# Two first-layer expert chunks moved into the last attention block, one second-layer chunk moved out of it

## The chip, the core and the metric

The kernel runs on one core of a Trainium2 chip. The core has five engines with queues of their own: TensorE (PE) for matrix products and transposes, VectorE (DVE), ScalarE (ACT) for copies, exponentials and Gelus, GpSimd (POOL), and SyncE (SP), which issues most DMAs. They meet only at semaphores. The metric is device time in microseconds (us), from the first to the last instruction and what lies around it, as the median of several executions.

## The reference, cut to what matters

One transformer layer on 16 batches of 512 tokens of 128 numbers, all float32:

```
x = x + attention(layernorm(x))      # 16 heads, blocks of 64 keys
x = x + experts(layernorm(x))        # 4 experts, 2 chosen per token
attention: each block of 64 queries sees its own block of keys and the
           block whose mean key scores best with its mean query
experts:   h = gelu(x @ w1[e] + b1[e]);  y[e] = h @ w2[e] + b2[e]
           out = sum of gate * (y[e] - constant[e] + constants), top 2 by x @ wr + br
```

## The kernel before

Batches b = 0 to 15 are a software pipeline. While the attention of batch b runs in eight blocks (m = 0 to 7), TensorE fills its gaps with the second expert layer of batch b-2 and with the projections of batch b+1; after block 7 comes a stretch, here called the burst, with the first expert layer of batch b-1. The order on each engine is written out by hand: one function per engine issues that engine's instructions in program order, and each instruction waits for counted semaphores.

A block m on TensorE is: `weighted` of the block before (16 products of exponentials and values, L346), `row_max` (L326, transposes that VectorE reduces to `nmax`), `scores` of the block after (L310), `shift` (L335, subtracts the maximum, needs `nmax`), fillers, `values` (L319). ScalarE takes the exponential of a block (L913) when `shift` is done, and `weighted` needs that.

Every second block, a pair of blocks is finished: ScalarE copies the pair's output out of PSUM (`o_copy`, L921), TensorE turns it (`o_rows`, L353), VectorE divides, TensorE turns it back (`o_columns`, L360), ScalarE copies (`attT`, L928), TensorE projects (`o_project`, L365), VectorE adds (L689). The fourth and last pair of a batch is finished inside the burst.

A first-layer chunk is `c_up(b-1, k)`, k = 0 to 15: three matmuls (L259, L260, L261) into a half of one of the two score banks, then a Gelu on ScalarE (L949). Four halves are used in turn, so chunk k waits for the Gelu of chunk k-4; from k = 13 on only two are, since the other bank takes the next batch's first scores. Chunk 13 waits for the Gelu of chunk 11. Behind chunk 13 stands `begin(b+1)`: `scores` and `values` of the next batch's block 0. These scores wait for Gelu 12 and for a DMA, the transfer `kv<-kv_chosen` (L1132) that brings the chosen key blocks. It is the last of a chain (POOL's gather, a store, a load on SP's queue) that begins in block 6.

A second-layer chunk is `c_down(b-2, n)`, n = 0 to 15 (L403, two records each in the trace). Two go into each block. After every fourth, VectorE multiplies by the gates (`c_gated`, L757), POOL adds (`c_sum`, L1049); after the last, TensorE turns the sum (`c_turn`, L419) and VectorE adds it (`c_add`, L764).

In the burst of the kernel before, `o_rows` stands behind chunk 1, `o_columns` behind 3, `o_project` behind 5, `c_turn` behind 8. ScalarE's order there is exponential of block 7, `attT` copy of the third pair, `o_copy` of the fourth pair, then Gelus 0 to 15 with one load of the Gelu table ahead of Gelu 0 and the `attT` copy behind Gelu 3.

Of the kernel before, what the change touches and what calls it, by code (L numbers as in the profile page):

```python
# [21 lines left out]
M = N // BS  # L22
T = N // P
SCALE = HD ** -0.5
EPS = 1e-5
E, HID = 4, 512
# [36 lines left out]
def layer(nc, x, wqkv_t, wproj_t, proj_b, w1, b1_t, w2, b2, wr, br, ident, head_sum,  # L63
          head_one, block_rank, row_mine, row_base, lane_base, expert_before, expert_rows, own_block, head_mask,
          query_rows, key_rows, out):
    with ExitStack() as ctx:
# [149 lines left out]
        UPS = E * C  # L216
# [40 lines left out]
        def tensor(pe):  # L257
# [104 lines left out]
            def o_project(b, pair):  # L362
                was = bank_v.next("proj", b, pair)
                pe.wait_ge(bank_v.free, was)
                pe.matmul(v_ps[:, 0:P], attT[:], wproj[:], start=True, stop=True).then_inc(bank_v.full, 1)  # L365

            def c_columns(b):
                pe.wait_ge(xn2_done, b + 1)
                columns(b, "xn2T", xn2)
# [26 lines left out]
            def c_down(b, n, bank="y"):  # L396
                (of, dst), e, c = banks[bank], n // C, n % C
                if c == 0:
                    was = of.next("down", b, e)
                    if was:  # L400
                        pe.wait_ge(of.free, was)
                pe.wait_ge(gelued, UPS * b + n + 1)
                ins = pe.matmul(dst[:], w2s[:, n, :], hid[:, n, :], start=(c == 0), stop=(c == C - 1))  # L403
                if c == C - 1:
                    ins.then_inc(of.full, 1)
# [58 lines left out]
            for b in range(B):  # L464
                for m in range(M):
                    if m >= 1 and b >= 2:
                        weighted(b, m - 1)
                    row_max(b, m)
                    if m >= 1 and b < 2:
                        weighted(b, m - 1)  # L470
                    edge = m in (0, M - 1)
                    if b >= 2 and edge:
                        c_down(b - 2, 2 * m)
                    if m + 1 < M:
                        scores(b, m + 1)
                    shift(b, m)
                    if b == 0 and m >= 3 or b == 1 and m not in (2, 3, 4):
                        keep_busy(5)
                    if b >= 1 and m == 0:
                        c_columns(b - 1)  # L480
                    if b >= 1 and m == 1:
                        c_route(b - 1, (2, 3))
                    if m in (3, 5, 7):
                        o_columns(b, (m - 3) // 2)
                    if m in (4, 6):
                        o_project(b, (m - 4) // 2)
                    if b >= 2 and not edge:
                        c_down(b - 2, 2 * m)
                    if m in (2, 4, 6):
                        o_rows(b, (m - 2) // 2)  # L490
                    if b >= 2:
                        c_down(b - 2, 2 * m + 1)
                    if m + 1 < M:
                        values(b, m + 1)
                    if b >= 1 and m == 0:
                        c_route(b - 1, (0, 1))
                    if b + 1 < B:
                        if b >= 1 and m == 1:
                            a_columns(b + 1)
                        if m in stages(b)[:3]:  # L500
                            project(b + 1, "qkv"[stages(b).index(m)])
                        if m == stages(b)[3]:
                            a_products(b + 1)
                    if b == 0 and m >= 5:
                        (bias_out, bias_sum, bias_columns)[m - 5]()
                    if b >= 1 and m == 6:
                        c_gates(b - 1)
                weighted(b, M - 1)
                o_project(b, T - 2)
                for k in range(UPS):  # L510
                    if b >= 1:
                        c_up(b - 1, k)
                    if k == 1:
                        o_rows(b, T - 1)
                    if k == 3:
                        o_columns(b, T - 1)
                    if k == 5:
                        o_project(b, T - 1)
                    if k == 8 and b >= 2:
                        c_turn(b - 2)  # L520
                    if k == (UP_SPREAD if b >= 1 else 0) and b + 1 < B:
                        begin(b + 1)
            b = B - 1
# [31 lines left out]
        def vector(v):  # L555
# [253 lines left out]
            for b in range(B):  # L809
                for m in range(M):  # L810
                    row_max(b, m)
                    if b + 1 < B:
                        q_at, k_at, _, products_at = stages(b)
                        if b >= 1 and m == 0:
                            a_stats(b + 1)
                        if b >= 1 and m == 1:
                            a_rows(b + 1)
                        if m == q_at + 1:
                            q_total = a_q_sum(b + 1)
                            a_q_parts(b + 1)  # L820
                        if m == k_at + 1:
                            k_total = a_k(b + 1)
                        if m == products_at:
                            a_qk(max(q_total, k_total))
                        if m == products_at + 1:
                            tied = a_select(b + 1)
                    if b == 0 and m == 6:
                        bias_out()
                    if b == 0 and m == 7:
                        bias_sum()  # L830
                    if b >= 1:
                        if m == 1:
                            c_route(b - 1)
                        if m == 2:
                            ranked = c_logits(b - 1)
                    if m + 1 < M:
                        block_max(b, m + 1)
                    if m in (4, 6):
                        o_project(b, (m - 4) // 2)
                    if m in (2, 4, 6):  # L840
                        o_rows(b, (m - 2) // 2)
                    if b >= 2 and m % 2:
                        c_gated(b - 2, m // 2)
                    if b == 0 and m == 2:
                        bias_masked()
                    if b >= 1 and b + 1 < B and m == 1:
                        a_columns(b + 1)
                    if b >= 1 and m == 3:
                        c_gates(b - 1, ranked)
                    if b >= 1 and m == 5:  # L850
                        c_split(b - 1)
                    if b >= 1 and m == 6:
                        c_gates_turned(b - 1)
                o_project(b, T - 2)
                if b == 0 and b + 1 < B:
                    block_max(b + 1, 0)
                o_rows(b, T - 1)
                o_project(b, T - 1)
                c_stats(b)
                c_rows(b)  # L860
                if b >= 2:
                    c_add(b - 2)
                if b >= 1 and b + 1 < B:
                    block_max(b + 1, 0)
            b = B - 1
# [20 lines left out]
        def scalar(act):  # L886
# [76 lines left out]
            for b in range(B):  # L963
                for m in range(M):
                    if m in (2, 4, 6):
                        o_copy(b, (m - 2) // 2)
                    shift_exp(b, m)
                    if b >= 1 and m == 0:
                        c_columns(b - 1)
                    if m in (3, 5, 7):  # L970
                        o_columns(b, (m - 3) // 2)
                    if m + 1 < M:
                        values(b, m + 1)
                    if b >= 1 and m == 2:
                        c_logits(b - 1)
                    if b + 1 < B:
                        if b >= 1 and m == 1:
                            a_columns(b + 1)
                        if m == stages(b)[2]:
                            a_v(b + 1)  # L980
                if b == 0:
                    act.wait_ge(bank_y.full, bank_y.at["bias_columns", 0])
                    act.copy(mT[:], y_ps[:, 0:E]).then_inc(bank_y.free, 1)
                o_copy(b, T - 1)
                for k in range(UPS):
                    if b >= 1:
                        c_up(b - 1, k)
                    if k == 3:
                        o_columns(b, T - 1)
                    if k == (UP_SPREAD if b >= 1 else 0) and b + 1 < B:  # L990
                        values(b + 1, 0)
# [536 lines left out]
```

## Time and profile before

| | us |
|---|---|
| median of 3 executions | 943.72 (943.45 to 947.8) |
| the profiled execution | 946.72 |
| its span, first to last instruction | 945.0 |
| one batch in the steady part | 54.3, and more where a DMA is waited for |

The profile has a page of totals and views of the trace behind it. A row of the timeline gives the start, the time until the last record's end, engine, line, operation, what is written from what, the count, and, in brackets, how long the engine was idle before it and who released it. Matmuls overlap, so the cost of one is read from its start to the start of the next, not from its length. PEld is TensorE's weight load.

### The profile page before, as it was taken

To read this page: it belongs to the slowest core of one execution; us is meant where nothing else is said; L and a number is where in the kernel's file an instruction comes from. 1 tells how busy PE (TensorE), PEld (TensorE's weight loads), DVE (VectorE), ACT (ScalarE), POOL (GpSimd) and SP (SyncE) were. 2 spreads that over 40 slices of the span, in tenths; PEclk is the share of its full clock that TensorE was granted. 3 is DMA by queue.
4 is the path that set the end of the run, shared out by engine and by line. 5 is a ranking of instruction groups with operands and counts; after the bars stand their busy time and mean duration, and the time that the engine had idled before them with its cause. 6 is when DMAs were issued, how large, how long until landed. Compare 5 with 4: busy or idle time off the path is not lost.

```text
span 945.0 us, 24244 instructions
## 1 busy us (share of the span) xinstructions
PE 876.3 (93%) x9638; PEld 578.6 (61%) x9638; DVE 555.0 (59%) x1554; ACT 459.4 (49%) x740; POOL 181.9 (19%) x183
## 2 busy tenths in 40 slices
PE   3797899999999999999999999999999999999995
PEld 2475666666657666665656666665756666575662
DVE  7445647475675747566574757567474756736321
ACT  1332463645537363644637364463736455373640
POOL 5601110212121121212111121212112121211111
PEclk8797999999999999999999999999999999999998
DMA  7440442615345260625426062533516153350110
GB/s 208 114 135 20 116 132 58 175 34 152 102 117 142 76 167 23 173 80 139 120 78 181 14 190 60 148 110 90 168 40 184 40 148 97 98 149 2 57 57 14
DMA packets 96022, 99.40 MB, mean 105 GB/s; under 512 B 8969, under 2 KB 82705, under 8 KB 95905
## 3 DMA queue, kind: packets, MB, share of 16 engines
q1 hardware_dynamic: 93168, 85.09, 32.5%
q0 software_dynamic: 2544, 12.58, 4.3%
q8 instruction: 78, 1.28, 0.6%
q14 instruction: 40, 0.32, 0.1%
q10 hardware_dynamic: 192, 0.13, 0.1%
HBM read 48.10 MB, written 28.71 MB: 81 GB/s over the span
## 4 chain that ended last, share of the span: by engine, by line
PE 58%; DVE 15%; issue 10%; DMA 7%; SPq 5%; ACT 3%; POOL 1%; DVEq 0%; POOLq 0%; ACTq 0%
PE y_ps L403 14%; PE s_ps L310 8%; PE o_ps L346 5%; SPq L1120 5%; PE s_ps L259 4%; PE s_ps L261 4%; PE s_ps L260 4%; DVE rmax L661 4%; DMA kv<-kv_chosen 3%; ACT hid L949 2%; PE s_ps L335 2%; DMA selected<-kv_table,index 2%; PE v_ps L319 2%; PE v_ps L326 2%; PE a_ps L376 2%
## 5 line engine op out<-in xcount | busy, mean ns | idle before, releaser
L403 PE MATMUL y_ps<-hid,w2s 128*128 128x512 f32 x480 | 240.8, 602 | 0.0
L913 ACT ACTIVATE prob<-s_ps 128x1024 f32<-128x1024 f32 x128 | 131.1, 1024 | 185.4 <-PE s_ps L335 185.4
L661 DVE TRANSPOSE_TENSOR_REDUCE rmax<-s_ps 128x16 bf16<-128x512 f32 x256 | 168.6, 701 | 58.8 <-PE s_ps L310 58.6
L949 ACT ACTIVATE hid<-s_ps,b1s 128x512 f32<-128x512 f32 x256 | 171.1, 688 | 36.5 <-PE s_ps L261 36.0
L310 PE MATMUL s_ps<-qdiag,kv 64*128 64x512 f32 x768 | 134.7, 456 | 7.2 <-DMA kv<-kv_chosen 4.5
L670 DVE TENSOR_REDUCE nmax<-v_ps 128x64 bf16<-128x256 bf16 x128 | 54.0, 422 | 105.4 <-PE v_ps L326 105.4
L259 PE MATMUL s_ps<-xnhi,w1hi 128*128 128x512 f32 x256 | 112.0, 437 | 1.5
L906 ACT COPY vaug<-v_ps 128x128 f32<-128x128 f32 x128 | 34.0, 265 | 162.1 <-PE v_ps L319 156.2
L1049 POOL TENSOR_TENSOR yT<-yT,gate_cols 128x512 f32<-128x512 f32 x48 | 61.6, 1282 | 259.0 <-DVE gate_cols L757 258.6
L310 PEld LDWEIGHTS s_ps<-qdiag,kv 64*128 64x128 f32 x768 | 85.6, 254 | 34.5 <-ACT hid L949 10.6
L261 PE MATMUL s_ps<-xnhi,w1lo 128*128 128x512 f32 x256 | 101.2, 395 | 0.0
L260 PE MATMUL s_ps<-xnlo,w1hi 128*128 128x512 f32 x256 | 100.6, 393 | 0.0
L403 PEld LDWEIGHTS y_ps<-hid,w2s 128*128 128x128 f32 x480 | 79.3, 196 | 27.2 <-issue 26.1
L346 PEld LDWEIGHTS o_ps<-prob,vaug 128*32 128x32 f32 x4096 | 63.8, 110 | 38.2 <-issue 24.1
L346 PE MATMUL o_ps<-prob,vaug 128*32 128x64 f32 x4096 | 84.1, 223 | 1.5 <-DVE att L680 0.3
L335 PEld LDWEIGHTS s_ps<-nmax,hone 64*128 64x128 bf16 x2048 | 37.6, 96 | 45.6 <-DVE nmax L670 27.9
L319 PEld LDWEIGHTS v_ps<-idn,kv 128*128 128x128 f32 x128 | 24.7, 193 | 63.9 <-DVE x L689 37.1
L757 DVE SCALAR_TENSOR_TENSOR gate_cols<-y_ps,mT,gate_cols 128x512 f32<-128x512 f32 x45 | 33.2, 739 | 49.5 <-PE y_ps L403 49.5
L259 PEld LDWEIGHTS s_ps<-xnhi,w1hi 128*128 128x128 f32 x256 | 50.0, 195 | 17.4 <-ACT hid L949 8.8
L335 PE MATMUL s_ps<-nmax,hone 64*128 64x64 bf16 x2048 | 52.9, 192 | 6.4 <-DVE nmax L670 6.4
L319 PE MATMUL v_ps<-idn,kv 128*128 128x128 f32 x128 | 41.1, 321 | 17.6 <-DVE x L689 15.2
L921 ACT COPY oT<-o_ps 128x512 f32<-128x512 f32 x64 | 37.5, 587 | 39.7 <-PE o_ps L346 39.4
(149 smaller groups left out, 1117.5 us busy)
## 6 DMA issues: line engine op xcount, KB each, us to landing
gate_cols<-gates SPq DMA_DIRECT2D x64, 256.0 KB, 5.2
kv_table<-stage SPq DMA_DIRECT2D x16, 768.0 KB, 3.9
kv<-stage SPq DMA_DIRECT2D x16, 768.0 KB, 6.4
kv_chosen<-selected SPq DMA_DIRECT2D x15, 768.0 KB, 5.3
kv<-kv_chosen SPq DMA_DIRECT2D x15, 768.0 KB, 4.9
qdiag<-qpair SPq DMA_DIRECT2D x504, 16.0 KB
xs<-in_x SPq DMA_DIRECT2D x16, 256.0 KB, 4.4
out_x<-x SPq DMA_DIRECT2D x16, 256.0 KB, 4.8
```

Of the source, the lines that this page charges most:

```text
L259: pe.matmul(dst, left_hi, right_hi, start=True, stop=False)
L260: pe.matmul(dst, left_hi, right_lo, start=False, stop=False)
L261: return pe.matmul(dst, left_lo, right_hi, start=False, stop=True)
L310: ins = pe.matmul(s_ps[i][:, half * N:(half + 1) * N].rearrange("p (h s) -> p h s", s=BS), keys, queries, start=n == 0, stop=False, skip_g ...
L319: pe.transpose(v_ps[:, 0:P], kv[b % 2][:, m, :, 2].bitcast(F32), idn[:]).then_inc(bank_v.full, 1)
L335: ins = pe.matmul(s_ps[i][:, half * N + h * BS:half * N + (h + 1) * BS], hone[r, h, :], nmax[i][r, :], start=False, stop=True, skip_group_ ...
L346: ins = pe.matmul(o_ps[32 * (h % HQ):32 * (h % HQ) + VW, h // HQ, i * BS:(i + 1) * BS], vaug[i][:, h, :], prob[i][:, h, :], start=True, st ...
L403: ins = pe.matmul(dst[:], w2s[:, n, :], hid[:, n, :], start=(c == 0), stop=(c == C - 1))
L661: v.tensor_reduce(rmax[m % 2][:, :, half * P // 2:half * P // 2 + HH].rearrange("p k h -> p h k"), s_ps[m % 2][:, half * N:(half + 1) * N] ...
L913: act.activation(prob[m % 2][:].rearrange("p h s -> p (h s)"), s_ps[m % 2][:], ACT.Exp, scale=SCALE).then_inc(exped, 1)
L949: act.activation(hid[:, k, :], up_ps[up_bank(k)], ACT.Gelu, bias=b1s[:, k:k + 1]).then_inc(gelued, 1)
L1049: g.tensor_tensor(yT[:], yT[:], gate_cols[(E * b + e) % NG][:], ALU.add).then_inc(summed, 1)
```

## The change

For every batch b from 1 on (the move of the second-layer chunk from 2 on):

- TensorE: chunks `c_up` 0 and 1 leave the burst. Chunk 0 stands between `row_max` and `shift` of block 7, chunk 1 behind `o_columns`. `c_down` 14 moves from ahead of `shift` to behind chunk 1. `c_down` 15 moves from block 7 to behind chunk 4 of the burst. `o_rows`, `o_columns`, `o_project`, `c_turn` of the burst each stand two chunks later by number: behind 3, 5, 7, 10.
- ScalarE: Gelus 0 and 1 stand ahead of the fourth `o_copy`; the `attT` copy stands behind Gelu 5.
- VectorE: the last `c_gated` moves from block 7 to between the last `o_rows` and `o_project`.

The diff, cut to its core:

```
--- before.py
+++ after.py
-                    edge = m in (0, M - 1)
+                    edge = m == 0
                     if b >= 2 and edge:
                         c_down(b - 2, 2 * m)
+                    if b >= 1 and m == M - 1:
+                        c_up(b - 1, 0)
                     if m + 1 < M:
                         scores(b, m + 1)
                     shift(b, m)
...
+                    if b >= 1 and m == M - 1:
+                        c_up(b - 1, 1)
                     if b >= 2 and not edge:
                         c_down(b - 2, 2 * m)
...
-                    if b >= 2:
+                    if b >= 2 and m + 1 < M:
                         c_down(b - 2, 2 * m + 1)
...
                 for k in range(UPS):
-                    if b >= 1:
+                    if b >= 1 and k >= 2:
                         c_up(b - 1, k)
-                    if k == 1:
+                    if b >= 2 and k == 4:
+                        c_down(b - 2, UPS - 1)
+                    if k == (3 if b >= 1 else 1):
                         o_rows(b, T - 1)
-                    if k == 3:
+                    if k == (5 if b >= 1 else 3):
                         o_columns(b, T - 1)
-                    if k == 5:
+                    if k == (7 if b >= 1 else 5):
                         o_project(b, T - 1)
-                    if k == 8 and b >= 2:
+                    if k == 10 and b >= 2:
                         c_turn(b - 2)
...
-                    if b >= 2 and m % 2:
+                    if b >= 2 and m in (1, 3, 5):
                         c_gated(b - 2, m // 2)
...
                 o_rows(b, T - 1)
+                if b >= 2:
+                    c_gated(b - 2, E - 1)
                 o_project(b, T - 1)
...
-                o_copy(b, T - 1)
+                if b == 0:
+                    o_copy(b, T - 1)
                 for k in range(UPS):
                     if b >= 1:
                         c_up(b - 1, k)
-                    if k == 3:
+                    if b >= 1 and k == 1:
+                        o_copy(b, T - 1)
+                    if k == (5 if b >= 1 else 3):
                         o_columns(b, T - 1)
```

TensorE's rows from behind `row_max` of block 7 to `o_rows` in the burst, batch 2, before the change. L403 is a second-layer chunk, L259 to L261 are a first-layer chunk, L335 is `shift`, L346 `weighted`, L353 `o_rows`:

```order
L403 MATMUL y_ps<-hid,w2s 128x512
L335 MATMUL s_ps<-nmax,hone 128x64 x16
L360 MATMUL v_ps<-idn,att 128x128
L403 MATMUL y_ps<-hid,w2s 128x512
L346 MATMUL o_ps<-prob,vaug 32x64 x16
L365 MATMUL v_ps<-wproj,attT 128x128
L259 MATMUL s_ps<-xnhi,w1hi 128x512
L260 MATMUL s_ps<-xnlo,w1hi 128x512
L261 MATMUL s_ps<-xnhi,w1lo 128x512
```

The same place after the change, up to `weighted`:

```order
L259 MATMUL s_ps<-xnhi,w1hi 128x512
L260 MATMUL s_ps<-xnlo,w1hi 128x512
L261 MATMUL s_ps<-xnhi,w1lo 128x512
L335 MATMUL s_ps<-nmax,hone 128x64 x16
L360 MATMUL v_ps<-idn,att 128x128
L259 MATMUL s_ps<-xnhi,w1hi 128x512
L260 MATMUL s_ps<-xnlo,w1hi 128x512
L261 MATMUL s_ps<-xnhi,w1lo 128x512
L403 MATMUL y_ps<-hid,w2s 128x512
L346 MATMUL o_ps<-prob,vaug 32x64 x16
```

A first-layer chunk has taken the place of the second-layer chunk ahead of `shift`, and between `shift` and `weighted` a first-layer chunk has been added.

ScalarE's rows from the exponential of block 7 on, batch 2, before. L921 is `o_copy`, L949 the Gelus, L928 the `attT` copies:

```order
L913 ACTIVATE prob<-s_ps 128x1024
L928 COPY attT<-v_ps 128x128
L921 COPY oT<-o_ps 128x512
L949 ACT_TABLE_LOAD
L949 ACTIVATE hid<-s_ps,b1s 128x512 x4
```

The same place after, where lines are eight later (L921 the exponential, L929 `o_copy`, L957 the Gelus, L936 the `attT` copies):

```order
L921 ACTIVATE prob<-s_ps 128x1024
L936 COPY attT<-v_ps 128x128
L957 ACT_TABLE_LOAD
L957 ACTIVATE hid<-s_ps,b1s 128x512 x2
L929 COPY oT<-o_ps 128x512
L957 ACTIVATE hid<-s_ps,b1s 128x512 x4
```

The table load and two Gelus now stand ahead of the copy that `o_rows` waits for.

## Rows read from the trace of the kernel before

**Rows 1.** The page: totals (busy us, share), and TensorE's granted clock in 40 slices.

```profile
PE 876.3 (93%) x9638; PEld 578.6 (61%) x9638; DVE 555.0 (59%) x1554; ACT 459.4 (49%) x740; POOL 181.9 (19%) x183
...
PEclk8797999999999999999999999999999999999998
```

**Rows 2.** Timeline of TensorE, block 7 and burst of batch 7 (start, us, line).

```profile
442.69 1.08 PE L403 MATMUL y_ps<-hid,w2s 128*128 128x512 f32 x2
443.70 0.41 PE L335 MATMUL s_ps<-nmax,hone 64*128 64x64 bf16 x16
444.04 0.33 PE L360 MATMUL v_ps<-idn,att 128*128 128x128 f32 x1
444.21 1.02 PE L403 MATMUL y_ps<-hid,w2s 128*128 128x512 f32 x2
445.23 0.65 PE L346 MATMUL o_ps<-prob,vaug 128*32 128x64 f32 x32
445.81 0.49 PE L365 MATMUL v_ps<-wproj,attT 128*128 128x128 f32 x2
446.06 0.48 PE L259 MATMUL s_ps<-xnhi,w1hi 128*128 128x512 f32 x1
...
446.85 0.39 PE L259 MATMUL s_ps<-xnhi,w1hi 128*128 128x512 f32 x1
...
447.53 0.60 PE L353 MATMUL o_ps<-idn,oT 128*128 128x128 f32 x4
447.89 0.48 PE L259 MATMUL s_ps<-xnhi,w1hi 128*128 128x512 f32 x1
...
449.36 0.27 PE L360 MATMUL v_ps<-idn,att 128*128 128x128 f32 x1
...
456.13 0.40 PE L261 MATMUL s_ps<-xnhi,w1lo 128*128 128x512 f32 x1
456.62 0.51 PE L259 MATMUL s_ps<-xnhi,w1hi 128*128 128x512 f32 x1
...
457.20 0.39 PE L261 MATMUL s_ps<-xnhi,w1lo 128*128 128x512 f32 x1
457.52 1.03 PE L310 MATMUL s_ps<-qdiag,kv 64*128 64x512 f32 x6
```

**Rows 3.** Timeline of ScalarE, the same stretch.

```profile
444.15 1.02 ACT L913 ACTIVATE prob<-s_ps 128x1024 f32<-128x1024 f32 x1 [2.06 <-PE s_ps L335]
445.07 0.26 ACT L928 COPY attT<-v_ps 128x128 f32<-128x128 f32 x1
445.95 0.59 ACT L921 COPY oT<-o_ps 128x512 f32<-128x512 f32 x1 [0.62 <-PE o_ps L346]
446.55 1.28 ACT L949 ACT_TABLE_LOAD   x1
447.85 2.42 ACT L949 ACTIVATE hid<-s_ps,b1s 128x512 f32<-128x512 f32 x4
...
461.00 1.28 ACT L913 ACT_TABLE_LOAD   x1
```

**Rows 4.** Timeline of VectorE, the same stretch.

```profile
442.89 0.42 DVE L670 TENSOR_REDUCE nmax<-v_ps 128x64 bf16<-128x256 bf16 x1 [0.68 <-PE v_ps L326]
...
451.29 0.29 DVE L689 TENSOR_TENSOR x<-v_ps,xs 128x128 f32<-128x128 f32 x1 [2.54 <-PE v_ps L365]
...
458.59 1.32 DVE L661 TRANSPOSE_TENSOR_REDUCE rmax<-s_ps 128x16 bf16<-128x512 f32 x2 [2.48 <-PE s_ps L310]
```

**Rows 5.** Waits of TensorE (total us, times, longest), and the longest in the timeline.

```profile
PE s_ps L310 <- DMA kv<-kv_chosen: 4.5, 8, 1.4
...
129.48 1.32 PE L310 MATMUL s_ps<-qdiag,kv 64*128 64x512 f32 x6 [1.39 <-DMA kv<-kv_chosen]
```

**Rows 6.** Busy time by stretch: us, PE, PEld, DVE, ACT, POOL, PEclk (granted clock).

```profile
129.50:133.50 4.00, 4.00 (x13) 2.58 (x13) 1.32 (x2) 0.95 (x2) 0.00 (x0) 0.57 0.53 181
457.50:460.10 2.60, 2.60 (x14) 1.83 (x14) 1.32 (x2) 1.45 (x3) 0.00 (x0) 1.00 0.43 140
```

## The prediction

> **What bounds the kernel now.** I read the page first, then the timelines of TensorE, ScalarE and VectorE over one batch, then TensorE's waits. The totals put TensorE at 93% busy, at the upper level of its clock (2.4 GHz, granted 1.0) from early on to the tail [rows 1]. So a gain has to be an idle stretch of TensorE that closes, and only the stretch from block 7 to the next batch's first scores is edited. In batch 7 it runs from the second-layer chunk at 442.69 to the scores at 457.52, 14.83 us [rows 2]. What is idle in it? Two places. `weighted` starts at 445.23, just behind the exponential that ends at 444.15 + 1.02 = 445.17 [rows 2, 3]. The chunk ahead of it took 1.02 us; the one ahead of `shift` took 1.01 and was not held up (`nmax` was ready at 442.89 + 0.42 = 443.31 [rows 4]), so nearly all of the 1.02 is work and a switch of shape, and at most 0.07 is a wait. And chunk 13 starts at 456.62, where matmuls in a row come 0.23 apart (446.85 to 447.53 is three of them, 0.68), so that 456.13 + 0.23 = 456.36 was due: 0.26 us for Gelu 11 [rows 2]. ScalarE's late start of its Gelus is not what holds it: between them the burst runs at matmul pace.
>
> The scores at 457.52 have a second bound, the DMA of the chosen keys. TensorE waited for it 8 times, 4.5 us in all, the longest 1.39 [rows 5]. One of the 8 is at the end of batch 0, where nothing moves; seven are among the 14 batch ends with moved work. The transfer's chain starts in block 6 and is not touched, so at those seven the burst can neither gain nor, up to the wait's length, lose.
>
> **The change, part by part.** I count from S, the start of `shift` in block 7.
>
> Ahead of S: a first-layer chunk replaces a second-layer one. A first-layer chunk takes 0.68, or 0.79 behind an instruction of another kind (446.06 to 446.85), and a switch to a half-height shape adds 0.09 (457.20 to 457.52 is 0.32 where 0.23 is the pace) [rows 2]. That is 0.77 to 0.88, I take 0.83, where 1.01 stood: S moves from 443.70 to 443.52. Its cover for `nmax` shrinks, but `nmax` was done at 443.31 and reaches TensorE some 0.05 later (exponential's end 445.17 to `weighted` 445.23): 443.36, so 0.16 us of cover is left and the edit costs nothing. Without that cover each 0.1 would cost 0.1 per batch.
>
> TensorE from S to `o_rows`: `shift` 0.34, `o_columns` 0.17, chunk 1 0.79, second-layer chunk 1.02, `weighted` 0.58, `o_project` 0.25, chunks 2 and 3 1.47 (446.06 to 447.53): S + 4.62 [rows 2]. The exponential ends at S + 1.47 and chunk 1 and the second-layer chunk fill until S + 2.32, so the 0.07 goes.
>
> ScalarE from S: today exponential done at S + 1.47, `attT` copy done at 445.33 = S + 1.63, then it waits 0.62 and copies [rows 3]. Now the table load follows the `attT` copy: S + 1.64 to S + 2.93. Gelu 0 starts at S + 2.94. Four Gelus take 2.42 with the last one 0.69 long, so they start (2.42 - 0.69) / 3 = 0.58 apart: Gelu 1 at S + 3.52, `o_copy` at S + 4.10, done 0.59 later, S + 4.69, seen by TensorE at S + 4.74 [rows 3].
>
> So **`o_rows` now waits for `o_copy`**: 0.12 us, and an instruction that was waited for starts without its weights preloaded: chunk 13 took 0.90 (456.62 to 457.52) where 0.68 + 0.09 = 0.77 is due, 0.13 more [rows 2]. Together 0.25. `o_rows` stands at S + 4.62 + 0.25 = 443.52 + 4.87 = 448.39. Today the copy had 447.53 - 446.54 = 0.99 us to spare.
>
> From `o_rows` to the scores: 457.52 - 447.53 = 9.99 today. Two chunks fewer (447.89 to 449.36, 1.47) and one second-layer chunk more: 0.93, the 1.02 less the switch of 0.09, or 0.86 if the 0.07 was a wait: 9.38 to 9.45. Chunk 13's 0.26 stays, because the work between chunks 11 and 13 is the same. New length: (443.52 - 442.69) + 4.87 + 9.38 = 15.08, or 15.15; against 14.83 that is 0.25 to 0.32 us per batch. **I take 0.3.** With both unknowns at their ends (switch costs 0.1 either way, restart 0 to 0.13) it is 0.1 to 0.45.
>
> What rides along: VectorE's add of the last projection (451.29, 3.76 behind `o_rows`) comes 1.7 us later, by 0.86 of `o_rows` and 0.86 of the chunk behind it; its chain has 2.48 us idle before the next batch's block maximum at 458.59, so 0.8 and the 0.3 by which the scores move are left: nothing [rows 4]. The last `c_gated` follows its chunk into the burst; `c_turn` stands six chunks behind it, over 4 us: nothing. SP's and POOL's orders are as before and none of their DMAs is issued from the moved code.
>
> Sum: 0.3 at the seven batch ends that do not wait for the DMA and at the end of batch 15, which has no scores behind it: 8 x 0.3 = 2.4. At the other seven the waits, (4.5 - 1.4) / 7 = 0.44 apart from the longest, take it up. In the profiled execution 946.72 becomes 949.1, its span 945.0 becomes 947.4. That execution lies 3.0 above the median, 1.7 of it outside the span. On the median I forecast 943.72 + 2.4 = **946.1**.
>
> **A rule that speaks against the change.** ScalarE's second table load of a batch starts at 461.00 right behind the last Gelu, the first one at 446.55 right behind a copy; both take 1.28, and Gelu 0 follows at 447.85, 0.02 behind [rows 3]. The Trainium skill, "ScalarE: Activation LUTs", What ACT_TABLE_LOAD costs, gives 1283 ns for the load and adds some 1380 ns of drain, 2.66 us for every switch. The load agrees; no drain is to be seen here. By that page's drain the estimate would be `o_copy` 1.38 us later and 1.7 us per batch, far slower.
>
> **The rivals.**
> Slower: the switch of tables hides a cost today. Between the `attT` copy's end (445.33) and the load (446.55) lie 1.22 us in which anything that must settle after an exponential would go unseen; now the load follows at once. The cost x is between 0 and 1.22 by these rows and falls whole on `o_rows`: per batch 0.3 + x. It decides from x = 0.3 on (8 x 0.6 = 4.8 us). At x = 1.2: 8 x 1.5 + 7 x 1.5 - 4.5 (the waits that absorb) = 18.0, 961.7. Against it: the load at 461.00 starts 0.02 behind a Gelu.
> Not absorbed: if the median's executions have fewer DMA waits than the profiled one, which is 3.0 longer, up to 15 ends pay 0.3: 4.5, 948.2.
> Nothing moves: `o_copy` is just in time and the burst costs as before: 943.7 to 944.5.
> Faster: `o_copy` in time, and both idle places (0.07 and 0.26) close because ScalarE runs ahead: 8 x 0.33 = 2.6, 941.1. In batch 1, after the wait of 1.39, TensorE's granted clock was 0.57 on average over the scores and what follows up to `row_max` (1.2 GHz for the most part), 4.0 us for what took 2.6 at 1.00 in batch 7 [rows 5, 6]; a shorter wait may spare these 1.4: 939.7. Against it: chunk 13 waits for a Gelu that itself follows chunk 11 at once, so an earlier start of ScalarE does nothing for it.
> That the change does not do what it says is excluded by the order of the instructions.
>
> **How the numbers follow.** The forecast (0.1 to 0.45 per batch, 944.5 to 947.3) 0.55; nothing moves 0.15; not absorbed 0.12; faster 0.10; slower 0.08. Half a per cent, 4.7 us, is what a measurement can tell: slower than 948.4 takes the slower rival, half of the case not absorbed and 0.04 of the forecast's own tail, 0.18; faster than 939.0 only the end of the faster case, 0.05; the rest, 0.77, is the same. The range leaves out half of the faster case and most of the slower one: 941.5 to 949.0.
>
> **What would show it.** Right: in the trace after, `o_rows` of the burst idle ahead with ScalarE's copy as its releaser, some 0.1 to 0.25 us in each of 15 batches; `o_copy` directly behind Gelu 1; chunk 13 still waiting for Gelu 11 by 0.26; waits for the chosen keys shorter by some 2 us in total. Wrong: `o_rows` without a wait (nothing moves or faster), a gap ahead of or behind the table load (slower), `shift` released by `nmax` (my cover of 0.16 was too little), or block maxima waiting for VectorE's own chain.

## The result

| | kernel before | changed kernel |
|---|---|---|
| median, us | 943.42 (940.48 to 947.8, 20 executions) | 947.08 (943.79 to 950.74, 20 executions) |
| ratio, 95% interval | | 1.0039 (1.0028 to 1.0050) |
| profiled execution, its span, us | 946.72, 945.0 | 944.43, 942.6 |

The changed kernel is slower by 3.7 us (2.6 to 4.7), 0.4%. It was forecast at 946.1, 2.4 over the median, within half a per cent. Note the last row: the two profiled executions stand the other way round, 2.4 us of span in favour of the change. One execution of each says nothing about 0.4% here; the stretch that was edited, batch by batch, does. From behind `row_max` of block 7 to the next scores, in batches 2 to 14 and where the scores do not wait for the keys, it takes 14.82 to 14.93 us in the kernel before and 15.11 to 15.14 in the changed one.

Totals and granted clock of the changed kernel, against [rows 1]:

```profile
PE 874.3 (93%) x9638; PEld 574.5 (61%) x9638; DVE 555.1 (59%) x1554; ACT 458.3 (49%) x740; POOL 182.1 (19%) x183
...
PEclk8798999999999999999999999999999999999998
```

The work is the same; nothing at this level tells the two apart. TensorE from behind `row_max` of block 7 to the next scores, batch 7 of the changed kernel, against [rows 2] (start, time to the last record's end, line):

```profile
439.77 0.48 PE L259 MATMUL s_ps<-xnhi,w1hi 128*128 128x512 f32 x1
...
440.65 0.41 PE L335 MATMUL s_ps<-nmax,hone 64*128 64x64 bf16 x16
440.98 0.33 PE L360 MATMUL v_ps<-idn,att 128*128 128x128 f32 x1
441.07 0.47 PE L259 MATMUL s_ps<-xnhi,w1hi 128*128 128x512 f32 x1
...
441.85 1.02 PE L403 MATMUL y_ps<-hid,w2s 128*128 128x512 f32 x2
442.80 0.65 PE L346 MATMUL o_ps<-prob,vaug 128*32 128x64 f32 x32
...
443.62 0.48 PE L259 MATMUL s_ps<-xnhi,w1hi 128*128 128x512 f32 x1
...
444.86 0.40 PE L261 MATMUL s_ps<-xnhi,w1lo 128*128 128x512 f32 x1
445.38 0.66 PE L353 MATMUL o_ps<-idn,oT 128*128 128x128 f32 x4
445.80 0.48 PE L259 MATMUL s_ps<-xnhi,w1hi 128*128 128x512 f32 x1
...
453.50 0.40 PE L261 MATMUL s_ps<-xnhi,w1lo 128*128 128x512 f32 x1
453.99 0.50 PE L259 MATMUL s_ps<-xnhi,w1hi 128*128 128x512 f32 x1
...
454.89 1.03 PE L310 MATMUL s_ps<-qdiag,kv 64*128 64x512 f32 x6
```

From 439.77 to 454.89 is 15.12 us, where it was 14.83. Matmuls of a chunk come 0.23 apart, so `o_rows` (L353) was due at 444.86 + 0.23 = 445.09 and started at 445.38, 0.29 late; it then took 0.42 to the next chunk instead of 0.36. That is 0.35. The rest of the stretch gained 0.06.

ScalarE in the same stretch, against [rows 3], and the weight load of `o_rows` with the idle time ahead of it and its releaser; then the sum of these waits over the execution (total us, times, longest):

```profile
441.10 1.03 ACT L921 ACTIVATE prob<-s_ps 128x1024 f32<-128x1024 f32 x1 [1.90 <-PE s_ps L335]
442.02 0.26 ACT L936 COPY attT<-v_ps 128x128 f32<-128x128 f32 x1
442.29 1.28 ACT L957 ACT_TABLE_LOAD   x1
443.59 1.27 ACT L957 ACTIVATE hid<-s_ps,b1s 128x512 f32<-128x512 f32 x2
444.75 0.58 ACT L929 COPY oT<-o_ps 128x512 f32<-128x512 f32 x1
```

```profile
445.38 0.42 PEld L353 LDWEIGHTS o_ps<-idn,oT 128*128 128x128 f32 x4 [0.55 <-ACT oT L929]
...
PEld o_ps L353 <- ACT oT L929: 8.5, 15, 0.8
```

The chain can be read off: exponential, `attT` copy, table load, two Gelus, copy, without a gap, and the copy's end at 444.75 + 0.58 = 445.33 is what releases `o_rows` 0.05 later. The weight load of `o_rows` waits for the copy in all 15 batches. (The 0.55 is idle time of the weight load, which in the kernel before starts under the matmuls at 447.31, 0.22 ahead of `o_rows`. TensorE's own loss is the 0.29.)

### The profile page after: what moved, and what is told of

Read it like the earlier page. It is cut to its first block, busy times and chain, and to the rows that moved or that the text cites. A ratio compares the mean times of both kernels' runs of the same rounds, so it can differ in the third digit from the quotient of the medians.

```text
span 942.6 us, 24244 instructions
## 1 busy us (share of the span) xinstructions
PE 874.3 (93%) x9638; PEld 574.5 (61%) x9638; DVE 555.1 (59%) x1554; ACT 458.3 (49%) x740; POOL 182.1 (19%) x183
## 4 chain that ended last, share of the span: by engine, by line
PE 58%; DVE 18%; issue 10%; ACT 6%; DMA 4%; SPq 2%; POOL 1%; DVEq 0%; POOLq 0%; ACTq 0%
PE y_ps L403 13%; PE s_ps L310 8%; PE s_ps L259 5%; PE o_ps L346 5%; PE s_ps L261 4%; PE s_ps L260 4%; DVE rmax L667 4%; ACT hid L957 3%; PE s_ps L335 3%; SPq L1131 2%; PE v_ps L319 2%; PE v_ps L326 2%; PE a_ps L376 2%; ACT L957 2%; PE o_ps L353 2%
## 5 line engine op out<-in xcount | busy, mean ns | idle before, releaser
L403 PE MATMUL y_ps<-hid,w2s 128*128 128x512 f32 x480 | 239.9, 600 | 0.0
L921 ACT ACTIVATE prob<-s_ps 128x1024 f32<-128x1024 f32 x128 | 131.2, 1025 | 182.5 <-PE s_ps L335 182.5
L957 ACT ACTIVATE hid<-s_ps,b1s 128x512 f32<-128x512 f32 x256 | 173.1, 690 | 51.6 <-PE s_ps L261 51.2
L259 PE MATMUL s_ps<-xnhi,w1hi 128*128 128x512 f32 x256 | 119.6, 467 | 1.5
L261 PE MATMUL s_ps<-xnhi,w1lo 128*128 128x512 f32 x256 | 100.9, 394 | 0.0
L403 PEld LDWEIGHTS y_ps<-hid,w2s 128*128 128x128 f32 x480 | 80.6, 194 | 29.6 <-issue 26.1
L346 PEld LDWEIGHTS o_ps<-prob,vaug 128*32 128x32 f32 x4096 | 63.5, 109 | 37.4 <-issue 24.5
L346 PE MATMUL o_ps<-prob,vaug 128*32 128x64 f32 x4096 | 83.7, 222 | 1.5 <-DVE att L686 0.3
L695 DVE TENSOR_TENSOR x<-v_ps,xs 128x128 f32<-128x128 f32 x64 | 17.7, 277 | 82.4 <-PE v_ps L365 82.4
L259 PEld LDWEIGHTS s_ps<-xnhi,w1hi 128*128 128x128 f32 x256 | 50.7, 198 | 19.1 <-ACT hid L957 8.8
L335 PEld LDWEIGHTS s_ps<-nmax,hone 64*128 64x128 bf16 x2048 | 37.5, 95 | 40.1 <-DVE nmax L676 22.5
L335 PE MATMUL s_ps<-nmax,hone 64*128 64x64 bf16 x2048 | 52.7, 192 | 6.5 <-DVE nmax L676 6.5
L261 PEld LDWEIGHTS s_ps<-xnhi,w1lo 128*128 128x128 f32 x256 | 48.0, 188 | 11.2
```

Source lines behind the costliest of these rows:

```text
L259: pe.matmul(dst, left_hi, right_hi, start=True, stop=False)
L261: return pe.matmul(dst, left_lo, right_hi, start=False, stop=True)
L335: ins = pe.matmul(s_ps[i][:, half * N + h * BS:half * N + (h + 1) * BS], hone[r, h, :], nmax[i][r, :], start=False, stop=True, skip_group_ ...
L346: ins = pe.matmul(o_ps[32 * (h % HQ):32 * (h % HQ) + VW, h // HQ, i * BS:(i + 1) * BS], vaug[i][:, h, :], prob[i][:, h, :], start=True, st ...
L921: act.activation(prob[m % 2][:].rearrange("p h s -> p (h s)"), s_ps[m % 2][:], ACT.Exp, scale=SCALE).then_inc(exped, 1)
L957: act.activation(hid[:, k, :], up_ps[up_bank(k)], ACT.Gelu, bias=b1s[:, k:k + 1]).then_inc(gelued, 1)
```

## Experiments

Two theories: A, the loss is the wait of `o_rows` for ScalarE's copy; B, the loss is TensorE's own, from a second-layer chunk set among first-layer chunks and more changes of kind. What the edits below have as base is the changed kernel unless said. All ratios are to the kernel before, timed on the same chip in turn (944.62 us beside the first four edits of the table, 945.41 beside the last). The stretch is that of batch 7; the waits of the scores for the chosen keys are those of the one profiled execution of each kernel (total us, times).

| run | stretch, us | waits for the keys | time, us | ratio, 95% interval |
|---|---|---|---|---|
| kernel before | 14.83 | 4.5 (8) | | 1 |
| changed kernel again | 15.12 | 1.7 (2) | 947.34 | 1.0031 (1.0015 to 1.0047) |
| copy behind Gelu 0 | 14.78 | 3.6 (5) | 945.81 | 1.0008 (0.9991 to 1.0024) |
| `o_rows` one chunk later | 14.79 | 4.5 (7) | 945.42 | 1.0004 (0.9989 to 1.0019) |
| copy behind Gelu 2 | 15.71 | 0.3 (1) | 953.29 | 1.0092 (1.0067 to 1.0117) |
| copy ahead of all Gelus | 15.50 | 1.7 (4) | 952.60 | 1.0072 (1.0044 to 1.0100) |

At the longer stretches less is waited for the keys, so part of what a longer stretch costs is taken up by waits that go. Each of these totals is from one execution.

**The copy one Gelu earlier.**

```
-                    if b >= 1 and k == 1:
+                    if b >= 1 and k == 0:
                         o_copy(b, T - 1)
```

> The changed kernel with ScalarE's last copy behind Gelu 0 instead of Gelu 1, nothing else moved. In the profiled batch 7 the stretch from behind row_max of block 7 to the next scores is 15.12 us in the changed kernel and 14.83 before. Theory A (the loss is the wait of o_rows for the copy, 0.29 us, and 0.06 of slower restart): the copy ends 0.58 earlier, o_rows waits no more, the stretch becomes 14.77, and the time goes to 0.998 to 1.000 of the kernel before. Theory B (the loss is TensorE's own: a second-layer chunk among first-layer chunks and more changes of kind): the wait of o_rows goes, but the stretch stays near 15.1 and the ratio near 1.004.

TensorE, then ScalarE, batch 7 of this kernel, then its waits for the chosen keys:

```profile
441.56 0.48 PE L259 MATMUL s_ps<-xnhi,w1hi 128*128 128x512 f32 x1
...
446.90 0.60 PE L353 MATMUL o_ps<-idn,oT 128*128 128x128 f32 x4
...
456.34 1.03 PE L310 MATMUL s_ps<-qdiag,kv 64*128 64x512 f32 x6
```

```profile
445.37 0.69 ACT L957 ACTIVATE hid<-s_ps,b1s 128x512 f32<-128x512 f32 x1
445.96 0.58 ACT L929 COPY oT<-o_ps 128x512 f32<-128x512 f32 x1
```

```profile
PE s_ps L310 <- DMA kv<-kv_chosen: 3.6, 5, 1.4
```

The copy is done at 446.54 and `o_rows` starts at 446.90 without a wait, 5.34 behind the start of the stretch instead of 5.61. 456.34 - 441.56 = 14.78: the whole loss is gone and 0.05 with it. That excludes B. The time falls back to the kernel before's but not below, just above what A expected (0.998 to 1.000), with an interval that reaches into it. In the profiled execution the waits for the keys are back.

**The reader one chunk later.** `o_rows` behind chunk 4, ahead of the second-layer chunk; ScalarE's copy stays behind Gelu 1.

```
-                    if k == (3 if b >= 1 else 1):
+                    if k == (4 if b >= 1 else 1):
                         o_rows(b, T - 1)
...
-                    if k == (5 if b >= 1 else 3):
+                    if k == (6 if b >= 1 else 3):
                         o_columns(b, T - 1)
-                    if k == (7 if b >= 1 else 5):
+                    if k == (8 if b >= 1 else 5):
                         o_project(b, T - 1)
```

> The changed kernel with o_rows behind chunk 4 of the burst (ahead of the second-layer chunk), o_columns behind 6, o_project behind 8; ScalarE's copy stays behind Gelu 1. Theory A: chunk 4 (0.7 us) covers the wait of 0.29, the stretch becomes 14.8, ratio 0.998 to 1.000, the same as with the earlier copy though nothing of ScalarE's start was changed. Theory B: stretch near 15.1, ratio near 1.004. If VectorE's chain behind the projection (1.11 us of idle left in the changed kernel, some 0.35 used here) were the limit, block maximum 0 of the next batch would start late and the ratio would be over 1.004.

```profile
440.58 0.48 PE L259 MATMUL s_ps<-xnhi,w1hi 128*128 128x512 f32 x1
...
446.60 0.60 PE L353 MATMUL o_ps<-idn,oT 128*128 128x128 f32 x4
...
455.37 1.03 PE L310 MATMUL s_ps<-qdiag,kv 64*128 64x512 f32 x6
```

The stretch is 14.79 and the ratio 1.0004, just above what A expected, like the run before. Covering the wait is worth the same as removing it, so it was the wait, and not where the copy stands on ScalarE. VectorE's chain, pushed later again, did not show: 0.43 us of idle was left ahead of the block maximum.

**The copy one Gelu later.**

```
-                    if b >= 1 and k == 1:
+                    if b >= 1 and k == 2:
                         o_copy(b, T - 1)
```

> The changed kernel with the copy behind Gelu 2, one Gelu (0.58 us) later. Theory A: o_rows waits 0.87 instead of 0.29, the stretch grows from 15.12 to 15.70, 15 batches x 0.58 = 8.7 us less what waits for the chosen keys take up: ratio 1.010 to 1.013. Theory B: the copy is not what sets the pace, ratio stays at 1.004.

```profile
441.46 0.48 PE L259 MATMUL s_ps<-xnhi,w1hi 128*128 128x512 f32 x1
...
447.65 0.66 PE L353 MATMUL o_ps<-idn,oT 128*128 128x128 f32 x4 [0.70 <-ACT oT L929]
...
457.17 1.03 PE L310 MATMUL s_ps<-qdiag,kv 64*128 64x512 f32 x6
...
PE s_ps L310 <- DMA kv<-kv_chosen: 0.3, 1, 0.3
```

15.71 against 15.70 expected: the third Gelu ahead of the copy costs its 0.58 in full. The time rose by 5.9 us over the changed kernel on the same chip, not by 15 x 0.59 = 8.8; the ratio is a little under what was expected, with an interval that reaches into it. Against the kernel before, the longer stretch is 15 x 0.88 = 13.2, and the waits for the keys, some 4 us there, are all but gone: 9 us are due, and the ratio makes 8.7.

**ScalarE's order as before.**

```
-                if b == 0:
-                    o_copy(b, T - 1)
+                o_copy(b, T - 1)
                 for k in range(UPS):
                     if b >= 1:
                         c_up(b - 1, k)
-                    if b >= 1 and k == 1:
-                        o_copy(b, T - 1)
```

> The changed kernel with ScalarE's order of before: the copy ahead of all Gelus and of the table load, TensorE's and VectorE's orders as changed. Theory A, by the times of the changed kernel's batch 7: the copy follows weighted and ends at 444.11, so o_rows (due at 445.09) does not wait; the table load then ends at 445.40 and Gelu 0 at 446.10, and chunk 4, which needs Gelu 0's half bank and is due at 445.45, waits 0.7. So the wait moves from o_rows to chunk 4 and grows: stretch 15.12 becomes 15.5, ratio 1.007 to 1.009. If only the place of the copy mattered, the stretch would be 14.8 and the ratio 1.000.

ScalarE of batch 7, then TensorE's `o_rows` and chunk 4:

```profile
446.90 0.59 ACT L929 COPY oT<-o_ps 128x512 f32<-128x512 f32 x1 [1.24 <-PE o_ps L346]
447.51 1.28 ACT L957 ACT_TABLE_LOAD   x1
448.80 3.00 ACT L957 ACTIVATE hid<-s_ps,b1s 128x512 f32<-128x512 f32 x5
```

```profile
448.48 0.60 PE L353 MATMUL o_ps<-idn,oT 128*128 128x128 f32 x4
449.54 0.50 PE L259 MATMUL s_ps<-xnhi,w1hi 128*128 128x512 f32 x1 [0.47 <-ACT hid L957]
...
PE s_ps L259 <- ACT hid L957: 7.0, 15, 0.5
```

The stretch is 15.50 as expected. The copy has to wait 1.24 us for `weighted`, the table load follows, and chunk 4, due 0.36 behind `o_rows` at 448.84, starts 0.70 late: it waits for Gelu 0. So with two chunks moved into block 7, the Gelus do have to start ahead of the copy; two of them are one too many.

**The changed kernel again**, beside the first three.

> The changed kernel itself, on the same chip as the other three: ratio 1.003 to 1.005 by both theories, with the stretch of 15.12 us in each batch; what varies is the waits for the chosen keys (7 batch ends before, 3 or 4 after in the first profiles).

As expected: 15.12 in the stretch, 1.0031.

**How much the waits for the keys take up.** In two kernels the next batch's second half of the keys is loaded from the batch's own table as soon as that has landed, in place of the gathered ones; the choice of the keys is left out in both. Edit, the same for the kernel before and the changed one:

```
                 j = b % 2
-                s.wait_ge(sel_out, 16 * b)
+                s.wait_ge(table_out[j], 16 * times(b, 2))
...
-                            chosen[b][:, :].rearrange("(m h) (d c) -> (h d) m c", m=M, d=HD)).then_inc(sel_in[j], 16)
+                            table[b][:, :].rearrange("(m h) (d c) -> (h d) m c", m=M, d=HD)).then_inc(sel_in[j], 16)
...
                         a_v(b + 1, bank_a, bank_a)
+                        take_selected(b + 1)
```

> The kernel before, with the chosen keys loaded from the batch's own table as soon as that has landed, in place of the gathered ones: the same transfer of 768 KB some 15 us earlier, so the scores of the next batch never wait for it (the gather and the store still run; the choice of the keys is left out). The waits of 4.5 us in the first profile go: ratio to the kernel before about 0.995. It is the base for the run keys_after.

> The changed kernel with the same early load of the keys. With no waits to take the delay up, Theory A expects all of it: 15 batches x 0.29 us = 4.4 us over keys_before, 0.0046 of the time, and a batch period of 54.60 against 54.33 at every batch end. If the changed kernel is slower by more than its wait (a rival: the measured 3.7 us in the medians with 2.4 forecast holds another loss), the difference is well over 4.4; if the early stretch at the lower clock or another place gives something back, it is well under.

The first row behind `row_max` of block 7 in batch 1 (there it is `weighted`), then the scores of batches 2 and 15, first in the kernel before so edited, then in the changed one:

```profile
115.03 0.65 PE L346 MATMUL o_ps<-prob,vaug 128*32 128x64 f32 x32
...
128.98 1.03 PE L310 MATMUL s_ps<-qdiag,kv 64*128 64x512 f32 x6
...
834.92 1.03 PE L310 MATMUL s_ps<-qdiag,kv 64*128 64x512 f32 x6
```

```profile
112.34 0.65 PE L346 MATMUL o_ps<-prob,vaug 128*32 128x64 f32 x32
...
127.02 1.03 PE L310 MATMUL s_ps<-qdiag,kv 64*128 64x512 f32 x6
...
836.94 1.03 PE L310 MATMUL s_ps<-qdiag,kv 64*128 64x512 f32 x6
```

705.94 and 709.92 us over 13 batches: 0.31 a batch. Batch 1 loses more: its stretch is 13.95 before and 14.68 changed, 0.73. It has no second-layer chunks, so nothing leaves block 7 for what comes in. The medians are 938.91 (ratio 0.9930, 0.9907 to 0.9953) and 943.37 (0.9991, 0.9976 to 1.0006): 4.5 us apart (5.8 by the two ratios) where 4.4 was expected. That is all of the delay; the width of the intervals does not tell whether anything is in it besides. The difference of the two kernels as they are, 3.7 (2.6 to 4.7), and 2.9 (1.4 to 4.4) where the changed kernel was run again, is less, as it should be if waits take some of it up, but these times do not tell it from 4.5.

**The load of the keys earlier on SP's queue.** In the traces the load is issued some 1.4 us after the store it waits for has landed, because five query copies stand ahead of it. SP's queue in batch 7 of the kernel before: the store, the five copies, the load.

```profile
445.33 0.58 SPq L1125 DMA_DIRECT2D kv_chosen<-selected  x1
...
446.57 5.12 SPq L1120 DMA_DIRECT2D qdiag<-qpair  x5
451.80 0.38 SPq L1132 DMA_DIRECT2D kv<-kv_chosen  x1
```

```
-                    place_q(b + 1, 1, range(4, 9))
                     take_selected(b + 1)
+                    place_q(b + 1, 1, range(4, 9))
```

> The kernel before with the load of the chosen keys issued ahead of five query copies on SP's queue instead of behind them; in the traces the store it waits for has landed some 1.4 us before the load is issued at most batch ends. If the waits of the scores are SP's queue, the load lands up to 1.4 us earlier, waits of 4.5 us fall below 1, ratio about 0.996. If they are the transfers themselves, ratio 1.000.

> The changed kernel with the load of the chosen keys issued ahead of the five query copies, as in take_before. With most waits gone nothing takes up the 0.29 us per batch: 4.0 to 4.5 us over take_before, ratio to the kernel before 0.999 to 1.001. If the early load alone made up for the change, the ratio would be near take_before's 0.995.

> The changed kernel with the copy behind Gelu 0 and the load of the chosen keys issued ahead of the five query copies. Theory A: the copy behind Gelu 0 gains 0.06 to 0.08 us per batch over the kernel before, which the waits hid; with the waits shortened some 1 us of it shows: ratio 0.994 to 0.996, at or below take_before. If the first Gelus' place is worth nothing even then, the two ratios are equal.

The store and the load of batch 7 in the kernel before so edited, 5.05 us apart instead of 6.47:

```profile
440.31 0.58 SPq L1125 DMA_DIRECT2D kv_chosen<-selected  x1
...
445.36 0.37 SPq L1132 DMA_DIRECT2D kv<-kv_chosen  x1
```

| early load in | time, us | ratio, 95% interval |
|---|---|---|
| the kernel before | 940.88 | 0.9951 (0.9932 to 0.9969) |
| the changed kernel | 943.93 | 0.9980 (0.9962 to 0.9998) |
| the changed kernel, copy behind Gelu 0 | 939.06 | 0.9930 (0.9907 to 0.9952) |

Waits for the keys in the last one (total us, times, longest), against 4.5, 8, 1.4 in [rows 5]:

```profile
PE s_ps L310 <- DMA kv<-kv_chosen: 0.6, 1, 0.6
```

In the kernel before so edited no scores wait for the keys, in the changed one they do once, for 0.2 us. So the waits were SP's queue: one line exchanged is worth 0.5%, about what the change under study took. With the waits gone the changed kernel lies 2.9 thousandths above the kernel before so edited, each against the kernel before on its own chip, the same sign as without; 4.0 to 4.5 us was expected and 2.7 is inside the width of the two intervals, no proof of the size. The last version is the fastest of the three and beats both kernels. That its order in block 7 adds to the early load is not resolved: 0.9930 and 0.9951 overlap; only its trace, at 54.25 us a batch against 54.31, says so.

## Why the prediction was right, and what was off in it

By its own steps:

- **Ahead of `shift`**: 0.83 predicted, 0.88 measured (439.77 to 440.65). `nmax`, ready at 440.42, did not hold it.
- **TensorE from S to `o_rows`**: due at S + 4.62 predicted, S + 4.44 measured. Chunk 1 starts 0.09 behind `o_columns`, where I had taken over the 0.17 of a second-layer chunk, and `weighted` follows its chunk after 0.95 (441.85 to 442.80), not 1.02: the 0.07 was a wait, as the first part of the prediction held possible and the sum did not use.
- **ScalarE from S**: TensorE sees the copy at S + 4.74 predicted, `o_rows` starts at S + 4.73. The table load starts 0.01 behind the `attT` copy and Gelu 0 0.02 behind the load's end. Nothing was hidden behind the old place of the load, so the slower rival falls, and with it the 1.38 us of drain that the Trainium skill ("ScalarE: Activation LUTs", What ACT_TABLE_LOAD costs) adds: no run here shows it. (The load at 461.00 stands 0.01 behind its Gelu, not 0.02; nothing rests on that.)
- **The wait**: 0.12 and 0.13 for the restart predicted, 0.29 and 0.06 measured. The sum, 0.35 for 0.25, is off by 0.17 of wait, because the second step had `o_rows` due 0.18 too late, less 0.07 of restart.
- **From `o_rows` to the scores**: 9.38 to 9.45 predicted, 9.51 measured, the 0.06 of restart in it, chunk 13's 0.26 as forecast (453.50 + 0.23 = 453.73, start at 453.99).
- **The stretch**: 15.08 to 15.15 predicted, 15.12 measured; 0.3 a batch. That `o_rows` was due earlier than I had it costs nothing, since the copy sets its start whatever TensorE does ahead of it. The other misses, 0.05 too little ahead of S and 0.07 too much for the restart, cancel by luck.
- **VectorE's chain**: 0.8 and 0.3 of idle left ahead of the block maximum predicted, 1.11 measured:

```profile
455.95 1.32 DVE L667 TRANSPOSE_TENSOR_REDUCE rmax<-s_ps 128x16 bf16<-128x512 f32 x2 [1.11 <-PE s_ps L310]
```

- **The sum over batches is the term that is off.** I had half of the batch ends take the delay up, 15 x 0.3 = 4.5 less 2.1, so 2.4. Measured are 3.7 (2.6 to 4.7), nearer to the rival that I called not absorbed (4.5), and, where the changed kernel was run again, 2.9 (1.4 to 4.4), nearer to the forecast. That the delay eats waits is borne out by the traces. They come to 4.5, 3.6 and 4.5 us in the three kernels with a stretch near 14.8, and to 2.3 and 1.7 in the two executions of the changed kernel: 2.2 less on average. The first of these two:

```profile
PE s_ps L310 <- DMA kv<-kv_chosen: 2.3, 4, 1.3
```

What I had missed is batch 1, at 0.73 instead of 0.3. With it the sum is 14 x 0.3 + 0.7 = 4.9 less 2.2 = 2.7, inside both intervals. I had also read the waits off one profiled execution as if every execution had them at the same seven batch ends. That execution lies 3.3 us above its kernel's median, the first of the changed kernel 2.7 below. (The 1.7 us outside the span, which I set against this, are there in every execution, 1.7 to 1.8 in the two profiled ones, and explain none of it.) What the waits are in a median execution no trace here shows, so whether the 1.0 between 2.7 and 3.7 is less absorption or the width of the measurement stays open.

## What to carry to other kernels

When work is moved ahead of a copy on an in-order engine, follow the copy's reader, not the engine's idle time: ScalarE was half idle, and still the reader's 0.99 us of cover was spent by a table load and two Gelus of 0.58, while one Gelu would have fitted. Read a change of this size from the edited stretch in several batches and not from the totals of one execution. And before tuning what stands ahead of a wait for a DMA, see when its issue could have gone: here one exchanged line on SP's queue gained about as much as the whole reordering lost.

## What had not been expected of the hardware

Early in batch 1 the granted clock of TensorE stays at its lower level (1.2 GHz) for a time that differs between executions with the same instructions up to there. Stretch by stretch (us, PE, PEld, DVE, ACT, POOL busy, PEclk), the kernel before, then the changed one:

```profile
70.70:129.50 58.80, 48.15 (x588) 36.37 (x588) 32.35 (x107) 26.24 (x44) 7.46 (x9) 0.88 0.33 88
75.00:90.00 15.00, 11.98 (x104) 9.24 (x104) 6.78 (x31) 2.81 (x5) 3.82 (x5) 0.54 0.09 23
```

```profile
71.10:127.30 56.20, 45.86 (x587) 34.27 (x587) 32.33 (x107) 25.93 (x44) 7.47 (x9) 0.94 0.34 93
75.00:90.00 15.00, 10.90 (x144) 8.44 (x142) 8.84 (x34) 3.65 (x6) 3.83 (x5) 0.77 0.10 25
```

Between 75 and 90 us the mean grant is 0.54 in one and 0.77 in the other, and the 15 us hold 104 against 144 instructions of TensorE; batch 1, from its scores to the next, takes 58.8 and 56.2 us. Of these 2.6, 2.4 lie ahead of `row_max` of block 7 (at 113.87 and 111.86), before anything that was edited. Both kinds came with the load of the keys earlier on SP's queue too, 0.77 in the kernel before so edited and 0.56 in the changed one, so it does not go with the change.

A second stretch at the lower level follows the wait of 1.39 at the end of batch 1 in the kernel before [rows 5, 6]; batch 2, from its scores to the next, takes 55.80 there and 54.59 in the changed kernel, where that wait was 0.49. So the 1.4 us that the "faster" rival had for a shorter wait do appear in this one pair of executions (1.2, and 0.3 that the longer stretch hides). They do not go with every long wait: in the changed kernel a wait of 1.35 at 510.9 left the mean grant from 510 to 516 at 1.00; with the copy behind Gelu 0 a wait of 1.39 at 730.58 was followed by a mean of 0.66 from 730 to 735. The two places together make 3.6 us, about as much as the change costs. With the shorter waits for the keys they are why the two profiled executions stand the other way round.
